# A LayerNorm-FFN-attention block: row sums in batches of eight key tiles, three of seven product adds on VectorE, and the norm work placed elsewhere in the order

## The edit

Row sums: a batch covers up to eight key tiles (`kt % 8 == 7`, or the unit's last tile) where it covered four, and the ring of exponentials has 12 places of 512 columns where it had 8. GpSimd's DMA scratch is set to 8192 bytes. FFN residual adds: before, ScalarE evicted products 0, 2, 3, 4, 5 and 6 to SBUF, VectorE added 0 (from SBUF) and 1 (from PSUM) into R, and GpSimd the other five. After, VectorE adds 1, 5 and 6 from PSUM in part 0, and 1 and 5 in part 1; ScalarE evicts the rest, and GpSimd adds them. Attention's order: the squares of the first three q and k tiles and the "norm" (1.5 units) and "bound", "root", "shift" (3 units) steps of heads 2 to 4 come later; the LayerNorm statistics of tokens 1024 and 1536 take other places among the first projections, and the variance of the last block is taken in the middle of the normalisation of the block before it. At the turn to the second sequence the token transposes come 2 to 4 slots earlier, and the first weight slab is made before the last product adds.

```diff
+    return EV_NO[f, ti, p, j, pos]
+
+
+EVICTED = ((0, 2, 3, 4), (0, 2, 3, 4, 6))
+ON_DVE = ((1, 5, 6), (1, 5))
+BIASED = (0, 2, 4, 6)
+EV_KEYS = [((st, seq), ti, p, j, pos) for seq in range(BPC) for st in ("f1", "f2") for ti in range(2)
+           for p in range(2) for j in range(4) for pos in EVICTED[p]]
+EV_NO = {key: n for n, key in enumerate(EV_KEYS)}
 
 
 AHEAD = 3
...
@@ -195,15 +194,16 @@
         self.add(("op" if kind == "op" else "proj", kind, h, nb, half), 1.0)
         if half == 1 and kind in "qk":
             if h >= 2:
-                self.after(1.5, ("sq", kind, h, nb))
+                self.after((4.0, 2.5, 1.5, 1.5)[nb], ("sq", kind, h, nb))
             elif nb == 3:
                 for i in range(4):
                     self.after(1.5, ("sq", kind, h, i))
             if nb == 3:
-                self.after(3.5, ("norm", kind, h))
+                late = 1.5 if 2 <= h < 5 else 0
+                self.after(3.5 + late, ("norm", kind, h))
                 if kind == "k":
                     for t, what in ((5.5, "bound"), (7, "root"), (8.5, "shift")):
-                        self.after(t, (what, h))
+                        self.after(t + 2 * late, (what, h))
 
 
 def attn_order():
@@ -231,8 +231,8 @@
             o.add(("pv", h, qb, kt, gi, ui), 0.25)
             if kt == 1:
                 o.hurry(ui - 1)
-            if kt % 4 == 3:
-                o.add(("sum", h, qb, kt // 4, gi, ui), 0.25)
+            if kt % 8 == 7 or kt == nkt - 1:
+                o.add(("sum", h, qb, kt // 8, gi, ui), 0.25 * (kt % 8 + 1) / 4)
             while put < (HALVES[h][qb] * (kt + 1) + nkt - 1) // nkt:
                 o.half(*(ops if h == HEADS - 1 else later).pop(0))
                 put += 1
...
@@ -250,19 +250,20 @@
 
 AT_SQ_ACT = {g: ((1024, 1536)[g // 4], 2 * (g % 4)) for g in range(8)}
 AT_SQ_PE = {g + 2: v for g, v in AT_SQ_ACT.items()}
-AT_MEAN = {6: 1024, 10: 1536}
-AT_MUSQ = {6: 1024, 10: 1536}
-AT_RSTD = {7: 1024, 11: 1536}
+AT_MEAN = {5: 1024, 9: 1536}
+AT_MUSQ = {5: 1024, 9: 1536}
+AT_RSTD = {6: 1024, 13: 1536}
 
 SCHED = attn_order()
 S_BANK = (0, 1, 2)
-SUM_OF = {i[4]: (i[5], i[3] // 4) for i in SCHED if i[0] == "pv"}
+SUM_OF = {i[4]: (i[5], i[3] // 8) for i in SCHED if i[0] == "pv"}
+RING = 12
 LAST_G = {i[5]: i[4] for i in SCHED if i[0] == "pv"}
 LAST_PROJ = [i[1:4] for i in SCHED if i[0] == "proj"][-1]
 
 
 def emit(tables):
-    nc = bass.Bass("TRN2", target_bir_lowering=False)
+    nc = bass.Bass("TRN2", target_bir_lowering=False, dynamic_dma_scratch_size=8192)
...
@@ -699,16 +700,17 @@
                         _, h, qb, batch, gi, ui = item
                         if batch == 0:
                             bank_free(5)
-                        for j in range(4):
-                            kt = 4 * batch + j
+                        last = min(8 * batch + 7, 4 * qb + 3)
+                        for kt in range(8 * batch, last + 1):
+                            j = kt % 4
                             w0 = 128 * max(0, kt - 4 * qb)
-                            p0 = ((gi - 3 + j) % 8) * 512
+                            p0 = ((gi - last + kt) % RING) * 512
                             if qb == 0:
                                 m = pe.matmul(ps[5][:, w0:512], onesb[:, :], pb[:, p0 + w0:p0 + 512], start=(kt == 0),
                                               stop=(kt == 3))
                             else:
                                 m = pe.matmul(ps[5][32 * j:32 * j + 32, w0:512], onesb[:, 0:32],
-                                              pb[:, p0 + w0:p0 + 512], start=(batch == 0), stop=(batch == qb))
+                                              pb[:, p0 + w0:p0 + 512], start=(kt < 4), stop=(kt >= 4 * qb))
                         m.then_inc(g["rs_mm"].sem, g["rs_mm"].up((seq, ui, batch)))
                         freed[5] = ("take", (seq, ui))
                     elif what == "comb":
@@ -785,8 +787,9 @@
                 act.wait_ge(g["lnv"].sem, g["lnv"].at(k))
                 act.activation(dev[:, :], dev[:, :], AF.Exp, scale=-0.5).then_inc(g["rstd"].sem, g["rstd"].up(k))
                 last = [("xnp" if on_pool(st, n0) else "xnd", (st, seq, n0, CC - 1))]
-                held["tA"] = last
-                held["rstd"] = last
+                if (st, n0) != ("at", NT):
+                    held["tA"] = last
+                    held["rstd"] = last
 
             def ln_squares(st, seq, n0, cc0=0, cc1=CC):
                 for cc in range(cc0, cc1):
...
@@ -1083,17 +1086,12 @@
                 oc, nh = 2 * j + OUT_OF[pos][0], OUT_OF[pos][1]
                 r = rsl(oc, ti * NT + nh * 512)
                 key = (f, ti, p, j, pos)
-                if pos == 1:
-                    dve.wait_ge(g["rad"].sem, g["rad"].at((f, ti, p, j, 0)))
-                elif p == 1:
-                    dve.wait_ge(g["rad"].sem, g["rad"].at((f, ti, 0, j, 1)))
-                if pos == 1:
-                    dve.wait_ge(g["m_mm"].sem, g["m_mm"].at(key))
-                    i = dve.scalar_tensor_tensor(r, ps[PRODUCTS[pos][0]][:, :], 0.5, r, ALU.mult, ALU.add)
-                else:
-                    dve.wait_ge(g["ev"].sem, g["ev"].at(key))
-                    i = dve.tensor_add(r, r, evt[ev_no(*key) % NE][:, :])
-                i.then_inc(g["rad"].sem, g["rad"].up(key))
+                if pos in (1, 5):
+                    dve.wait_ge(g["rap"].sem, g["rap"].at((f, ti, p, j, {1: 0, 5: 2}[pos])))
+                dve.wait_ge(g["m_mm"].sem, g["m_mm"].at(key))
+                b = 3 if PRODUCTS[pos][0] == 0 and j % 2 == 1 else PRODUCTS[pos][0]
+                dve.scalar_tensor_tensor(r, ps[b][:, :], 0.5, r, ALU.mult, ALU.add).then_inc(
+                    g["rad"].sem, g["rad"].up(key))
 
             def ffn(st, seq):
                 f = (st, seq)
@@ -1146,9 +1144,14 @@
                                 make(feed[5 + j], 0)
                             if new and j == 3 and p == 0:
                                 make(feed[8], 0)
+                            if j > 0:
+                                residual_add(f, ti, p, j - 1, 5)
+                                if p == 0:
+                                    residual_add(f, ti, p, j - 1, 6)
                             for k, c in todo[:2]:
                                 ln_one(*k, c)
-                            residual_add(f, ti, p, j, 0)
+                            if j == 3 and a and a[0] == "f1" and a[2] == 0:
+                                make_slab((a[1], "f1", 0))
                             if new and j < 3:
                                 make(feed[5 + j], 1)
                             if new and j == 3 and p == 0:
@@ -1158,8 +1161,10 @@
                                 weight_sums(f, ti, p, 5 + j)
                             for k, c in todo[2:]:
                                 ln_one(*k, c)
-                            if j == 3 and a and a[0] == "f1" and a[2] == 0:
-                                make_slab((a[1], "f1", 0))
+                            if j == 3:
+                                residual_add(f, ti, p, j, 5)
+                                if p == 0:
+                                    residual_add(f, ti, p, j, 6)
 
             def start():
 
@@ -1180,8 +1185,10 @@
                 ln_sum("at", seq, 1024)
                 ln_sum("at", seq, 1536)
                 ln_var("at", seq, 1024)
-                ln_apply("at", seq, 1024)
-                ln_var("at", seq, 1536)
+                for cc in range(CC):
+                    ln_one("at", seq, 1024, cc)
+                    if cc == 3:
+                        ln_var("at", seq, 1536)
                 ln_apply("at", seq, 1536)
                 held["nsq"] = [("xnd", ("at", seq, 1536, CC - 1))]
                 turn, scoring = 0, False
```

More of the change, by code:

```diff
@@ L115 @@
 FINAL_POS = {(0, 0): 1, (0, 1): 5, (1, 0): 6, (1, 1): 4}
-EVICTED = (0, 2, 3, 4, 5, 6)
 NE = 6
@@ L287, in emit @@
         sqt = sb("sqt", [128, 1024], BF16)
-        pb = sb("pb", [128, 4096], BF16)
+        pb = sb("pb", [128, 512 * RING], BF16)
         lt = sb("lt", [128, DM], BF16)
@@ L345, in added @@
             pos = FINAL_POS[oc % 2, (n0 // 512) % 2]
-            name = "rad" if pos == 1 else "rap"
+            name = "rad" if pos in ON_DVE[1] else "rap"
             e.wait_ge(g[name].sem, g[name].at(((st, seq), n0 // NT, 1, oc // 2, pos)))
@@ L529, in side @@
                 if a[0] == "f1" and a[2] == 0:
-                    if slot == 48:
+                    if slot == 46:
                         turn_tokens("f1", a[1])
-                    if slot == 53:
+                    if slot == 49:
                         even_row((a[1], "f1", 0), 0)
@@ L577, in ffn @@
                                 m.then_inc(g["m_mm"].sem, g["m_mm"].up((f, ti, p, j, pos)))
-                                freed[b] = ("ev" if pos in EVICTED else "rad", (f, ti, p, j, pos))
+                                freed[b] = ("ev" if pos in EVICTED[p] else "rad", (f, ti, p, j, pos))
```

(34 more changed lines are left out.)

## What the kernel has to compute

```python
def ffn(x, W1, b1, W2, b2, scale):       # token-dependent low-rank products join W1 and W2
    even, odd = lt[:, ::2, :], lt[:, 1::2, :]        # lt: 16 tokens of the normed x
    m1 = (even[:, :4, :, None] * odd[:, :4, None, :]).reshape(Bx, Hx, Dx)
    m2 = (even[:, 4:, :, None] * odd[:, 4:, None, :]).reshape(Bx, Dx, Hx)
    h = x @ W1.T + scale * einsum('bsd,bhd->bsh', x, m1) + b1
    h = gelu(h)
    return h @ W2.T + scale * einsum('bsh,boh->bso', h, m2) + b2

x = x + 0.5 * ffn(layernorm(x), W1, b1, W2, b2, scale)
x = x + causal_attention(layernorm(x), gamma, w_qkv, w_out)   # rows normed by their l2 first
x = x + 0.5 * ffn(layernorm(x), W1, b1, W2, b2, scale)
```

## Where the time went without the edit

| | |
|---|---|
| time, median of 3 runs | 2782.63 us (2777.68 to 2782.95) |
| the profiled execution's own time | 2785.36 us |
| its span, slowest core (core 2) | 2783.7 us (all cores 2760.2 to 2783.7) |
| TensorE busy | 2635.4 us, 95% |
| VectorE, ScalarE, GpSimd busy | 1632.5, 1262.6, 677.9 us |
| chain that ended last | TensorE 79%, VectorE 10%, issue 5%, DMA 3%, ScalarE 2%, GpSimd 1% |

### Profiler output for the unedited kernel

One profiled execution on the slowest core, in us unless ns is written; L12 is line 12 of the kernel. 1 busy time (PEld: TensorE's weight loads), 2 busy tenths in 40 slices (PEclk: granted clock), 3 DMA queues, 4 the chain that ended last, 5 costly groups with the idle time before them and its releaser, 6 DMA issues.

```text
span 2783.7 us, 42261 instructions; the slowest of 8 cores (2760.2 to 2783.7 us)
## 1 busy us (share of the span) xinstructions
PE 2635.4 (95%) x12528; PEld 1158.7 (42%) x12528; DVE 1632.5 (59%) x2162; ACT 1262.6 (45%) x2063; POOL 677.9 (24%) x539
## 2 busy tenths in 40 slices
PE   4999999999998999989989999998999989999998
PEld 1444444344443444434434444443444434444444
DVE  5667425756667667642467673275666767767413
ACT  3334334456676233433533533444667752353333
POOL 0153162100000115325232351440000010235123
PEclk9999999999999999999999999999999999999999
DMA  6795221201001168652286842231000104675223
GB/s 177 224 274 176 90 91 61 46 16 31 16 1 46 46 200 265 212 171 91 76 270 215 256 152 76 76 74 33 16 16 16 23 25 135 198 257 188 85 91 107
DMA packets 58070, 321.75 MB, mean 116 GB/s; under 512 B 6528, under 2 KB 6656, under 8 KB 25088
## 3 DMA queue, kind: packets, MB, share of 16 engines
q1 hardware_dynamic: 43648, 281.29, 30.9%
q0 software_dynamic: 14208, 37.75, 6.0%
HBM read 251.92 MB, written 83.89 MB: 121 GB/s over the span
## 4 chain that ended last, share of the span: by engine, by line
PE 79%; DVE 10%; issue 5%; DMA 3%; ACT 2%; POOL 1%; DVEq 0%; SPq 0%; ACTq 0%; POOLq 0%
PE ps L548 29%; PE ps L574 24%; PE ps L637 7%; PE ps L680 4%; PE ps L694 4%; PE ps L633 4%; DVE wb L1032 2%; PE ps L604 2%; DMA xn<-wall 2%; DVE tA L1256 1%; PE ps L472 1%; PE ps L710 1%; PE ps L495 1%; PE ps L461 1%; DVE wb L1062 1%
## 5 line engine op out<-in xcount | busy, mean ns | idle before, releaser
L548 PE MATMUL ps<-xn,wb 128*128 128x512 bf16 x4096 | 928.3, 383 | 28.4 <-DVE wb L1032 17.5
L574 PE MATMUL ps<-arena,wb 128*128 128x512 bf16 x3584 | 792.3, 381 | 8.8 <-DVE R L1092 7.8
L548 PEld LDWEIGHTS ps<-xn,wb 128*128 128x128 bf16 x4096 | 402.4, 99 | 537.1 <-issue 73.9
L833 ACT ACTIVATE arena<-ps,small 128x512 bf16<-128x512 f32 x512 | 351.4, 687 | 515.4 <-PE ps L548 515.3
L1329 POOL TENSOR_TENSOR R<-R,pb 128x512 f32<-128x512 f32 x192 | 258.8, 1349 | 1167.7 <-ACT pb L853 1158.6
L574 PEld LDWEIGHTS ps<-arena,wb 128*128 128x128 bf16 x3584 | 352.0, 98 | 447.7 <-issue 35.2
L1032 DVE SCALAR_TENSOR_TENSOR wb<-ps,oddc,xn 128x512 bf16<-128x512 f32 x512 | 347.2, 743 | 179.3 <-PE ps L495 104.1
L931 ACT ACTIVATE pb<-ps,negm 128x512 bf16<-128x512 f32 (+3 forms) x640 | 372.0, 623 | 157.7 <-PE ps L680 107.3
L1073 DVE TENSOR_TENSOR arena<-arena 128x1024 bf16<-128x1024 bf16 x64 | 45.2, 706 | 438.0 <-ACT arena L833 438.0
L853 ACT ACTIVATE pb<-ps 128x512 f32<-128x512 f32 x192 | 114.7, 597 | 349.6 <-PE ps L574 349.6
L637 PE MATMUL ps<-xn,wb 128*128 128x512 bf16 x1024 | 257.2, 386 | 15.9 <-ACT arena L897 14.8
(11 more groups left out here) (101 smaller groups left out, 2114.2 us busy)
## 6 DMA issues: line engine op xcount, KB each, us to landing
xn<-wall SPq DMA_DIRECT2D x128, 1024.0 KB, 7.4
kept<-wb SPq DMA_DIRECT2D x64, 1024.0 KB, 9.9
wb<-kept SPq DMA_DIRECT2D x64, 1024.0 KB, 4.9
wb<-wall POOLq DMA_DIRECT2D x16, 1024.0 KB, 8.8
outT<-R POOLq DMA_DIRECT2D x24, 512.0 KB, 7.8
R<-xT SPq DMA_DIRECT2D x16, 512.0 KB, 13.0
R<-xT POOLq DMA_DIRECT2D x16, 512.0 KB, 10.7
outT<-R SPq DMA_DIRECT2D x16, 256.0 KB, 6.4
```

What stands on the lines that cost most here:

```text
L548: m = pe.matmul(ps[i][:, :], wt[:, cc * 512 + i * 128: cc * 512 + (i + 1) * 128], xsl(st, cc, t0 + nh * 512), start=(cc == 0), stop=(cc == ...
L574: m = pe.matmul(ps[b][:, :], wt[:, x % 2 * 512 + x // 2 * 128: x % 2 * 512 + x // 2 * 128 + 128], act_block(blk, x), start=(pos in (0, 1, ...
L833: act.activation(dst, ps[i][:, :], AF.Gelu, bias=b1c[:, hc:hc + 1]).then_inc(g["gelu"].sem, g["gelu"].up((f, ti, p, n, nh, i)))
```

## On the chip

The kernel now needs 1.0% less time.

| | before | after |
|---|---|---|
| time, median | 2782.79 us | 2757.76 us |
| span, slowest core | 2783.7 us | 2752.7 us |
| median span of the two dies' cores | 2768.9, 2772.0 us | 2742.7, 2747.3 us |
| VectorE, ScalarE, GpSimd busy | 1632.5, 1262.6, 677.9 us | 1600.2, 1202.3, 618.9 us |

The ratio after to before is 0.9896, 95% interval 0.9866 to 0.9926. Single executions in which one die ran at a lower clock (3170.6 us after, 2994.46 us before) are in the medians of this table but not in the ratio; without them the medians are 2756.31 us after and 2782.63 us before, and with these the experiments are compared.

A forecast was written before the change was run, and what follows sets the result against it. TensorE was taken to bound the kernel, busy 2635.4 of 2783.7 us; -11 (row sums) - 9 (first projections) - 5 (norms) - 3 (turn) + 3 (adds) = -25, so 2758 us, 8 times in 10 between 2742 and 2774.

The forecast's parts named there:

- Row sums: In attention's scoring: 64 fewer batches, each 0.21 us getting in and out of column groups, 13 us, of which 11 counted.
- The first projections, 9 us: Attention's first projections: of TensorE's 14.8 us waiting for ScalarE's evictions behind a reciprocal root, the moved variance returns 9.
- Later norms, 5 us: Attention: half of the heads with waits for squares (13.2 us) and bounds (9.8 us) get later norms, gaining 5 us.
- The turn to the second sequence, 3 us: At the turn to the second sequence: a gain of 3 us.
- The product adds, 3 us: FFN: product adds on VectorE hold PSUM banks longer; two such waits cost 7.8 us already; a loss of 3 us.
- The strongest way to the other side: FFN token half 0: adds behind DMA-waiting weight making, 36 waits of some 1 us; about 2805 us; slower overall: chance 0.07.
- That moving adds between the other engines could gain little in the FFN: FFN stretches: TensorE is busy 212.87 of 214 us, so moving adds between the other engines can gain little.

## Looking back

### Why the prediction was right, and which of its steps were not

The prediction was 2758 us, and 2757.76 us was measured. That it came out so close is luck, for errors of both signs met: attention gave about 39 us where 25 had been counted, and the product adds cost about 18 where 3 had been. **The main cause of the gain is attention's order and its row sums (23.8 us in the two scoring stretches, 15.1 us in the two first projections), and it is held down by product adds that stand too late in VectorE's order: 16 to 19 us, the first by the down-projections, the second by the time, 2756.31 us (the executions at a lower clock left out) against 2737.16 us with the adds as before.**

- *Row sums, 64 batches fewer at 0.21 us, 13 us by the rows, 11 counted: right.* With eight key tiles in a batch and a longer ring as the only change, the two scoring stretches lost 12.9 us. A batch of four took 0.43 us, one of eight 0.64. That ScalarE would have waited without the longer ring, no run shows.
- *The first projections, 9 us: right in place, too small, and not for the reason given.* The step was that ScalarE's evictions stand behind a reciprocal root that waits for VectorE. The move of the LayerNorm statistics alone took 15.3 us from the two stretches (71.4 and 71.4 to 63.7 and 63.8). Not a reciprocal root held ScalarE up but the square of a mean. Timelines of the kernel before on one core, ScalarE and then TensorE:

```profile
530.96 0.60 ACT L775 ACTIVATE tA<-ps 128x512 f32<-128x512 f32 x1 [9.56 <-DVE xn L1002]
531.45 0.59 ACT L897 ACTIVATE arena<-ps 128x512 bf16<-128x512 f32 x1
```

```profile
532.40 5.95 PE L637 MATMUL ps<-xn,wb 128*128 128x512 bf16 x18 [6.51 <-ACT arena L897]
```

ScalarE stood 9.56 us before L775, because the tile `tA` counted as in use until VectorE had normalised the whole block before (L1002); the eviction L897 stood behind it, and TensorE 6.51 us behind that. The change drops this hold for the one block whose tile it is not, and both waits of 6.5 us, one in each sequence, are gone: 13.0 us where 9 had been counted. What had not been counted at all is the clock. Windows of the same core, before, over the wait and after it (us; busy time of TensorE, weight loads, VectorE, ScalarE and GpSimd; granted clock; DMA share; GB/s):

```profile
526.00:529.50 3.50, 0.00 (x0) 0.00 (x0) 3.29 (x6) 0.00 (x0) 0.00 (x0) 0.99 0.00 0
529.50:536.30 6.80, 3.90 (x10) 1.42 (x11) 3.93 (x6) 3.63 (x7) 0.00 (x0) 0.50 0.00 0
```

TensorE had been idle, and for 6.8 us from 529.5, in the last part of the wait and behind it, the granted clock was 0.50, that is 1.2 GHz of 2.4. In the changed kernel no core shows the lower level in these stretches (7 us a stretch before, mean of the cores). The wait itself was the larger part of what it cost: of the 7.6 us that a stretch lost, 6.5 were this wait, less 0.5 us of a new wait for VectorE's normalised block. The 3.90 us of TensorE work in the window at 0.50 would take about half as long at the full clock, so the clock is worth some 1.9 us a stretch, an estimate from this row.

- *Later norms, 5 us: the gain was there, the reason was not.* With the norms back at their old places the scoring stretches took 10.7 us more. But TensorE's waits for squares and bounds, which were to shrink from 23.0 us, are 22.9 us after the change. With the longer row-sum batches alone they rise to 27.1 us, and with the norms back at their old places they are 27.1 us too, so in these waits the later norms only take that rise away, some 4 of the 10.7 us. The clock can be 2.8 us more (15.8 us at the lower level in the two stretches with the norms back, 10.2 with the later norms, at half the speed). The cause of the other 4 us stays open; a scoring stretch that no edit touches moved by 3.5 us between two kernels.
- *The turn to the second sequence, 3 us: not seen.* Its two stretches, the last down-projection of f2 and the next up-projection, lost 0.9 us, and the second of them varies by more than that from core to core (65.2 to 67.8 us before, 62.1 to 69.6 after).
- *The product adds, 3 us: the step that failed, by a factor of six.* The step was that an add on VectorE holds its PSUM bank longer than an eviction. It was sized from the 7.8 us that two waits for such adds cost before, read as the price of a bank held by VectorE. The traces show another cause for these two. Timelines of the kernel before, VectorE and TensorE, around the longer of the two waits:

```profile
1177.68 6.76 DVE L1095 TENSOR_TENSOR R<-R,pb 128x512 f32<-128x512 f32 x1
1184.36 2.71 DVE L1032 SCALAR_TENSOR_TENSOR wb<-ps,oddc,xn 128x512 bf16<-128x512 f32 x4
1187.00 0.68 DVE L1092 SCALAR_TENSOR_TENSOR R<-ps,R 128x512 f32<-128x512 f32 x1
```

```profile
1187.92 7.29 PE L574 MATMUL ps<-arena,wb 128*128 128x512 bf16 x21 [4.44 <-DVE R L1092]
```

The add from PSUM (L1092) took 0.68 us; what was late was the add from SBUF ahead of it (L1095), with 6.76 us beside a busy GpSimd, and with 6.85 us before the other wait. The change takes that add away from VectorE, and with it these two waits; the 22.7 us of after are 26 new ones. The strongest way to the other side, that the adds stand in VectorE's order behind weight making that waits for DMA, a rival of 2805 us, was the right mechanism, but no wait for DMA shows in it: at none of the 26 places (slowest core) did VectorE stand for more than 0.1 us in the five instructions ahead of the late add; at 20 of them half a slab stood right before it, at the six of token half 1 a weight sum. It had been counted at 36 places with 1 us each, all in token half 0, as a case that leaves the waits of attention unshortened, while 26 places with 0.9 us came beside attention's gains. The fault is the order alone: with the same adds ahead of the slab making the kernel took 2727.34 us, against 2756.31 us behind it, and with the adds where they had been before the change 2737.16 us. VectorE's queue runs in order (the Trainium skill, "PSUM — Partial Sum Buffer", Engine vs sequencer instructions, calls the queues of ScalarE, VectorE and GpSimd strict FIFO), and the trace agrees: in the first down-projection of the changed kernel product 5 had ended before the second round of products began, TensorE came to the bank again and stood until 134.96, and VectorE's add of product 5 began at 134.03, right behind four slab instructions that began at 131.39.
- *That moving adds between the other engines could gain little in the FFN: wrong for part 1 of token half 0.* With the adds from PSUM in the right order these four stretches took 10.9 us less than with the adds as before. 4.6 us of it are TensorE's waits behind VectorE's SBUF adds beside GpSimd in f2, which are gone (means of the cores); the rest is not split up.

### What to carry to other kernels

When an engine takes over the read-out of a PSUM bank, put that instruction in its order by when the bank is wanted again, ahead of any long work whose result is wanted later: here the same adds cost 19 us in one place and gave 10 in another, against leaving them where they were. Let the engine that shares work with GpSimd read from PSUM rather than from SBUF where there is the choice. Going into column groups of the array and out again cost some 0.21 us at each batch here, whether it held four matmuls or eight, so group such matmuls, and then look again at the waits that the larger batch lengthens for others. A wait of TensorE is to be priced with the low-clock stretch that it brings, here some 2 us on top of 6.5, and a sum that comes out right should still be taken apart by stretches.

### What the runs showed of the hardware that was not expected

In the first projections of the kernel before, the granted clock fell to 0.50 within a TensorE wait of 6.51 us, on every core, and stayed there for 6.8 us (10.2 on one core), past the wait's end; the two stretches lost 7.6 and 7.5 us when both were gone.

A float32 add of 128x512 on VectorE took 0.69 us as a median and 6.85 us at worst with both operands in SBUF; the add with one operand in PSUM, halved on the way, took 0.69 us at worst (views of the two lines of the kernel before; minimum, median, maximum in ns, first and last start):

```profile
L1095 DVE TENSOR_TENSOR R<-R,pb x64: 677/693/6847, 124.2 to 2767.2; 128x512 f32<-128x512 f32 x64
```

```profile
L1092 DVE SCALAR_TENSOR_TENSOR R<-ps,R x64: 673/691/693, 130.4 to 2768.1; 128x512 f32<-128x512 f32 x64
```

The slow one of 6.76 us ran while GpSimd had five operations without a pause, 1177.71 to 1183.88, and ended just behind them, at 1184.44. The Trainium skill, "GPSIMD Engine Reference", Specifications, names contention on GpSimd's SBUF interfaces with VectorE instructions that have two SBUF inputs; the trace agrees, and shows that one such instruction can lose the whole of GpSimd's busy stretch. Over the eight cores of the kernel before, 165 of the 512 adds with both operands in SBUF had no GpSimd operation beside them, and none of these took over 0.69 us; the other 347 took 1.45 us as a median. Of the 512 adds from PSUM 311 ran beside a GpSimd operation, and none took over 0.69 us. No run here took GpSimd's operations away by themselves, so that the two are tied by these times and not by an experiment.
